# First attention with operands padded to 32 rows and columns, three one-bank max buffers, and a score step that uses the row groups of the same-numbered max step

## The chip, the core and the metric

The kernel runs on one core of a Trainium2 chip. A core has TensorE (matrix products; the trace keeps its weight loads apart, as PEld), VectorE (DVE), ScalarE (ACT), GpSimd (POOL), and the queue of SyncE (SP), which issues the transfers here. Each engine works through its own list in order, and they meet at semaphores. Results of matmuls go to PSUM, which has eight banks of 512 float32 numbers in each of 128 partitions. The metric is the device time of the whole program in microseconds. Smaller is better.

## The reference

The program is a chain of four attention and four feed-forward layers on 2048 tokens of 128 numbers. The change lies in the first attention and in the stage that loads the input. With 16 heads of 8 numbers, that layer computes

```python
qkv = (x @ Wqkv.T + bqkv).reshape(B, H, S, 3 * hd)     # S = 2048, hd = 8, H = 16
q, k, v = jnp.split(qkv, 3, axis=-1)
scores = jnp.einsum('bhsd,bhtd->bhst', q, k) / math.sqrt(hd)
vals = jnp.einsum('bhst,bhtd->bhsd', jax.nn.softmax(scores, axis=-1), v)
```

so there are 16 score matrices of 2048 by 2048, each from products over only 8 numbers.

## The kernel before

The layer runs in `l0_attend`. Queries and keys are split in a rounded part and a rest (`hi`, `lo`), written to a DRAM buffer (`place`, L457), and read back head by head (`load`, L466, 24 transfers) so that each head stands in four row groups: partitions 0 to 23, 32 to 55, 64 to 87 and 96 to 119, each with a quarter of the keys. The 24 rows are 3 products of 8 numbers. A 25th row holds the maximum of each query, so that the score matmul subtracts it.

The work is cut in 32 units (a head and half of its queries) of 16 steps. On TensorE, step g has three parts:

- `max` (L309): two matmuls of 128 queries against 512 keys, each in one row group of a pair. They fill the two banks of one `mx` buffer, of which there are two. VectorE reduces both banks with one 1024-wide instruction (L428) and then frees the buffer.
- `scores` (L328): two matmuls of 512 queries against 128 keys, again in one pair of row groups. They belong to a step 21 places earlier than the max (`LEAD0`), since the maxima must first be known. Each goes to one of three one-bank `st` buffers. ScalarE exponentiates each with a 512-wide instruction (L408).
- `values` (L345), in every second step: four products of 128 by 9 numbers (8 of v and a one) with the exponentials of two earlier steps, in four column groups. In the trace each is two matmuls, so eight in all.

The two steps from one block of values to the next are called a pair here, 8 to a unit and 256 in all. Which row groups a step uses is set by `max_step` and `score_step`:

```python
        return u, 2 * a + b % 2, b // 2          # max_step: pair of row groups b // 2
        return u, b % 2, 1 - b // 2, a           # score_step: pair 1 - b // 2
```

Here b is the step number modulo 4. Because the score step lags by 21, that is by 1 modulo 4, the score matmuls that stand behind the max matmuls with b = 1 are those with b = 0. So in the first step of a pair the max matmuls use one pair of row groups and the score matmuls the other; in the second step both use the same.

Once in a unit ScalarE copies the finished sums out (L395), for which the next block of values waits, and TensorE turns them by a matmul with a selection matrix (`ot`, L313), which takes an `mx` buffer as well. The projections of q and k come first (L293), that of v for tokens 0 to 511 right behind them, and the other three of v (L298, L299) between the first max steps. The first 21 steps have no scores.

Of the kernel before, what the change touches and what calls it, by code (L numbers as in the profile page):

```python
# [15 lines left out]
P = 128  # L16
D = 128
# [61 lines left out]
def load_stage(nc, x_dram, X, ident, ones, sems):  # L79

    x_loaded, ident_zero, consts_done = sems
    with nc.Block() as block:
        @block.sync
        def _(sp):
            sp.dma_start(X[:, :, :], x_dram.rearrange("b (t p) d -> p (b t) d", p=P)).then_inc(x_loaded, 16)
            sp.wait_ge(x_loaded, 16)

        @block.gpsimd
        def _(pool):
            nc.gpsimd.memset(ident[:, :], 0.0).then_inc(ident_zero, 1)  # L90
            nc.gpsimd.memset(ones[:, :], 1.0).then_inc(ident_zero, 1)
            pool.wait_ge(ident_zero, 2)
            nc.gpsimd.affine_select(out=ident[:, :], in_=ident[:, :], compare_op=ALU.not_equal, fill=1.0,
                                    base=0, pattern=[[-1, P]], channel_multiplier=1).then_inc(consts_done, 1)
            pool.wait_ge(consts_done, 1)
# [87 lines left out]
def l0_attention(nc, W, norm, X, xnT, ident, ones):  # L183
    with ExitStack() as ctx:
        sb, ps, sem = stage_memory(nc, ctx, "l0a")
        vals = sb("vals", [P, H0, D])
        with ExitStack() as actx:
            used = l0_attend(nc, actx, W, norm, xnT, vals, ones)
        with ExitStack() as octx:
            token_major_out(nc, octx, "l0o", W, W["L0_attn_Wo"], W["L0_attn_bo"], vals, X, ident, ones, used)  # L190
# [12 lines left out]
BUF0, MX0, ST0, PT0 = 3, 2, 3, 6  # L203
# [3 lines left out]
def l0_attend(nc, ctx, W, norm, xnT, vals, ones):  # L207
# [27 lines left out]
    V = sb("V", [P, H0, J0, HD0 + 1])  # L235
    QS = sb("QS", [P, BUF0, S], F32R)
    KS = sb("KS", [P, BUF0, KPG0 * P], F32R)
    mpair = sb("mpair", [P, 2, TILES0, 2])
# [4 lines left out]
    mx = ps("mx", [P, MX0, 2, CW])  # L243
    st = ps("st", [P, ST0, CW])
# [4 lines left out]
    parts_out = [sem(f"parts_out{c}") for c in range(NC)]  # L249
    heads_in = [sem(f"heads_in{i}") for i in range(BUF0)]  # L250
    ks_set, v_set, v_done, ov_zeroed = sem("ks_set"), sem("v_set"), sem("v_done"), sem("ov_zeroed")
# [11 lines left out]
    def score_step(g):  # L263
        u, s = divmod(g, STEPS0)
        a, b = divmod(s, 4)
        return u, b % 2, 1 - b // 2, a

    def tasks_of(g):
        out = []
        if g < ALL:  # L270
            out.append(("max", g))
        if g in (2, 4, 6):
            out.append(("v", g // 2))
        u, s = divmod(g - LEAD0, STEPS0)
        if s == 7 and 1 <= u <= UNITS0:
            out.append(("ot", u - 1))
        return out

    plan = [[("qk", c) for c in range(NC)] + [("v", 0)]] + [tasks_of(g) for g in range(END)]
    slot = {key: n for n, key in enumerate(key for tasks in plan for key in tasks)}  # L280

    with nc.Block() as block:
        @block.tensor
        def _(pe):
            def mx_task(key):
# [4 lines left out]
                o = mx[:, n % MX0, :, :]  # L290
                if kind == "qk":
                    for j in range(2):
                        last = nc.tensor.matmul(o[:, j, :], Wt[:, j, :], xnT[:, i * CW:(i + 1) * CW],  # L293
                                                start=True, stop=True)
                elif kind == "v":
                    for t in range(TPC):
                        at = slice((TPC * i + t) * P, (TPC * i + t + 1) * P)
                        nc.tensor.matmul(o[:, 0, t * D:(t + 1) * D], xnT[:, at], Wt[:, 2, :], start=True, stop=False)  # L298
                        last = nc.tensor.matmul(o[:, 0, t * D:(t + 1) * D], ones[0:1, 0:P], bv[0:1, :],  # L299
                                                start=False, stop=True)  # L300
                elif kind == "max":
                    u, tile, pair = max_step(i)
                    h, half = divmod(u, 2)
                    if i % (2 * STEPS0) == 0:
                        pe.wait_ge(heads_in[h % BUF0], 16 * LOADS0 * (h // BUF0 + 1))
                    for e in range(2):
                        r = slice(32 * (2 * pair + e), 32 * (2 * pair + e) + R0)
                        q = QS[r, h % BUF0, half * HALF0:(half + 1) * HALF0].rearrange("r (k i) -> r i k", i=TILES0)
                        last = nc.tensor.matmul(o[:, e, :], q[:, tile, :], KS[r, h % BUF0, :], start=True, stop=True)  # L309
                else:  # L310
                    pe.wait_ge(o_copied, i + 1)
                    for j in range(TPC):
                        last = nc.tensor.matmul(o[:, 0, 32 * j:32 * (j + 1)], osb[:, i % 2, j * P:(j + 1) * P],  # L313
# [3 lines left out]
            def scores(g):  # L317
                u, qc, pair, a = score_step(g)
                h, half = divmod(u, 2)
                if g % STEPS0 == 0:  # L320
                    pe.wait_ge(m_placed[u % 2], 16 * GR0 * (u // 2 + 1))
                for e in range(2):
                    b = 2 * g + e
                    if b >= ST0:
                        pe.wait_ge(exp_done, b - ST0 + 1)
                    r = slice(32 * (2 * pair + e), 32 * (2 * pair + e) + R0 + 1)
                    at = half * HALF0 + qc * CW
                    nc.tensor.matmul(st[:, b % ST0, :], KS[r, h % BUF0, a * P:(a + 1) * P], QS[r, h % BUF0, at:at + CW],  # L328
                                     start=True, stop=True).then_inc(st_full, 1)

            def values(k):
                u, n = divmod(k, QUADS0)
                pe.wait_ge(exp_done, 4 * (k + 1))
                if n == 0:
                    if u == 0:
                        pe.wait_ge(ov_zeroed, 1)
                    else:
# [26 lines left out]
        def _(act):  # L364
# [4 lines left out]
            def fill(c):  # L369
                n = slot[("qk", c)]  # L370
                act.wait_ge(mx_full, n + 1)
                if c >= 2:
                    act.wait_ge(split, c - 1)
                nc.scalar.activation(full[:, c % 2, 0, :], mx[:, n % MX0, 0, :], ACT.Identity,
                                     bias=scaled_bias[:, :], scale=scale).then_inc(full_done, 1)
                nc.scalar.activation(full[:, c % 2, 1, :], mx[:, n % MX0, 1, :], ACT.Identity,
                                     bias=bias[:, 1:2]).then_inc(full_done, 1)
                act.wait_ge(full_done, 2 * (c + 1))
                act.sem_inc(mx_free[n % MX0], 1)
                nc.scalar.activation(hi[:, :, c * CW:(c + 1) * CW], full[:, c % 2, :, :], ACT.Copy).then_inc(rounded, 1)  # L380

            def fill_v(i):
# [3 lines left out]
                                     mx[:, n % MX0, 0, :].rearrange("p (t j c) -> p t j c", t=TPC, c=HD0),  # L386
# [12 lines left out]
            act.wait_ge(v_set, 1)  # L399
            for i in range(NC):  # L400
                fill_v(i)
            for g in range(ALL):
                if g >= PT0:
                    act.wait_ge(pv_done, (g - PT0) // 2 + 1)
                for e in range(2):
# [9 lines left out]
        def _(dve):  # L415
            nc.vector.memset(ov[:, :], 0.0).then_inc(ov_zeroed, 1)
# [5 lines left out]
            for key in slot:  # L422
                kind, i = key
                n = slot[key]
                if kind == "max":
                    u, tile, pair = max_step(i)
# [6 lines left out]
                    if i % STEPS0 == STEPS0 - 1:  # L433
                        if u >= 2:
                            dve.wait_ge(m_placed[u % 2], 16 * GR0 * (u // 2))
                        nc.vector.tensor_tensor(mrow[:, u % 2, :], mpair[:, u % 2, :, 0], mpair[:, u % 2, :, 1],
                                                ALU.max).then_inc(m_done, 1)
                elif kind == "ot":
                    h, half = divmod(i, 2)
                    dve.wait_ge(mx_full, n + 1)  # L440
                    o = mx[:, n % MX0, 0, 0:32 * TPC].rearrange("p (j q c) -> p j q c", q=2, c=16)
# [8 lines left out]
        @block.gpsimd  # L450
        def _(pool):
            nc.gpsimd.memset(KS[:, :, :].bitcast(F32), -1.0).then_inc(ks_set, 1)
            nc.gpsimd.memset(V[:, :, :, :], 1.0).then_inc(v_set, 1)

        @block.sync
        def _(sp):
            def place(c):  # L457
                at = slice(c * CW, (c + 1) * CW)
                sp.wait_ge(rounded, c + 1)
                sp.dma_start(parts[0, :, :, at].rearrange("i p s -> p i s"), hi[:, :, at].bitcast(F32)  # L460
                             ).then_inc(parts_out[c], 16)
                sp.wait_ge(split, c + 1)
                sp.dma_start(parts[1, :, :, at].rearrange("i p s -> p i s"), lo[:, :, at].bitcast(F32)
                             ).then_inc(parts_out[c], 16)

            def load(h):  # L466
                sp.wait_ge(parts_out[h // TPC], 32)
                if h >= BUF0:
                    sp.wait_ge(st_full, 4 * STEPS0 * (h - BUF0 + 1))
# [11 lines left out]
            sp.wait_ge(ks_set, 1)  # L481
# [1677 lines left out]
def program(nc, W, x, out):  # L2159
    with ExitStack() as ctx:  # L2160
# [5 lines left out]
        load_stage(nc, x, X, ident, ones, (sem("x_loaded"), sem("ident_zero"), sem("consts_done")))  # L2166
        W["loads"] = Loads(sem("weights_loaded"))
        norm_sems = norm_semaphores(sem)
        for r, i in enumerate(range(8)):
# [3 lines left out]
            if i == 0:  # L2173
                l0_attention(nc, W, norm, X, xnT, ident, ones)
# [83 lines left out]
```

## Time and profile before

| what | us |
|---|---|
| median of 3 runs (3782.7 to 3792.18) | 3783.51 |
| the profiled execution, its own time | 3783.76 |
| its span, first to last instruction | 3782.0 |
| first max matmul | 49.27 |
| first score matmul | 91.78 |
| end of the last values of this attention | 1269.98 |

Times in the trace are counted from the first instruction. The profiled execution is 0.25 us above the median, and 1.8 us of it lie outside the span. The granted clock is a share of the full 2.4 GHz: 0.50 is 1.2 GHz.

### The profile page before, as it was taken

The page shows a single profiled execution, that of the slowest core. Times are in us where ns is not written, and L with a number is a line of the kernel's source. Part 1 is how long each engine was busy: PE and PEld are TensorE (multiplying, and loading weights), DVE is VectorE, ACT ScalarE, POOL GpSimd, SP SyncE. Part 2 cuts the span into 40 slices and gives each one's busy share as a digit, 9 for nine tenths or more (in the row PEclk, how much of TensorE's full clock was granted, in tenths as well). Part 3 has the DMA queues.
Part 4 walks back from the last instruction along what each step waited for, and adds up shares of the span by engine and source line. Part 5 has one row for each costly group of instructions (what it writes and reads, how often), then busy time and mean ns, then how long its engine had stood idle before and what let it go on. Part 6 is the DMA issues. An engine that isn't in the chain of part 4 may idle for free. (4 is left out here: it accounts for less than half of the span.)

```text
span 3782.0 us, 40627 instructions
## 1 busy us (share of the span) xinstructions
PE 3351.0 (89%) x14344; PEld 1691.4 (45%) x14344; DVE 2344.3 (62%) x4243; ACT 1438.6 (38%) x2536; POOL 797.2 (21%) x621
## 2 busy tenths in 40 slices
PE   5999999999999879999999999999999756566799
PEld 2333333333333445555555555555554332344577
DVE  4555555555555157777777777777774567666554
ACT  1444444444444314444444444444444221100253
POOL 0000000000000014444444444444444000144100
PEclk6555555555555579999999999999999858555599
DMA  4111111111110041111111111111110000000000
GB/s 89 11 11 12 22 12 11 15 18 12 11 11 1 7 101 23 34 29 33 34 29 29 31 30 34 34 34 34 34 34 1 11 6 2 0 1 1 28 1 12
DMA packets 71887, 83.96 MB, mean 22 GB/s; under 512 B 26358, under 2 KB 61868, under 8 KB 65196
## 3 DMA queue, kind: packets, MB, share of 16 engines
q1 hardware_dynamic: 71684, 81.36, 11.5%
q8 instruction: 114, 1.87, 0.2%
q14 instruction: 89, 0.73, 0.1%
HBM read 25.10 MB, written 5.24 MB: 8 GB/s over the span
## 5 line engine op out<-in xcount | busy, mean ns | idle before, releaser
L428 DVE TENSOR_REDUCE l0s_mpair<-l0s_mx 128x1 f32<-128x1024 f32 x512 | 626.9, 1224 | 520.9 <-PE l0s_mx L309 486.3
L914 ACT ACTIVATE l1a_PT<-l1a_st 128x512 f32<-128x512 f32 x1024 | 604.8, 598 | 876.7 <-PE l1a_st L823 869.9
L931 DVE TENSOR_REDUCE l1a_m<-l1a_aux 128x1 f32<-128x512 f32 x1024 | 673.4, 686 | 186.9 <-PE l1a_aux L786 171.6
L408 ACT ACTIVATE l0s_PT<-l0s_st 128x512 f32<-128x512 f32 x1024 | 534.0, 597 | 642.3 <-PE l0s_st L328 642.3
L882 POOL TENSOR_TENSOR l1a_acc<-l1a_acc,l1a_PT 128x1024 f32<-128x1024 f32 x224 | 556.3, 2483 | 715.3 <-ACT l1a_PT L914 715.3
L328 PE MATMUL l0s_st<-l0s_QS,l0s_KS 25*128 25x512 f32 x1024 | 531.8, 753 | 4.2 <-ACT l0s_PT L408 4.2
L345 PE MATMUL l0s_ov<-l0s_PT,l0s_V 128*9 128x512 f32 x2048 | 485.1, 1040 | 39.1 <-ACT l0s_osb L395 35.5
L836 PE MATMUL l1a_ov<-l1a_PT,l1a_V 128*64 128x512 f32 x2048 | 512.1, 622 | 0.0
L821 PE MATMUL l1a_st<-l1a_QA,l1a_KA 128*128 128x512 f32 x1024 | 451.1, 441 | 2.4 <-issue 2.3
L823 PE MATMUL l1a_st<-l1a_QB,l1a_KB 65*128 65x512 f32 x1024 | 413.5, 404 | 0.0
L786 PE MATMUL l1a_aux<-l1a_KA,l1a_QA 128*128 128x512 f32 x1024 | 404.6, 437 | 6.9 <-DMA l1a_QA<-l1a_lo 5.4
L986 DVE TENSOR_TENSOR l1a_acc<-l1a_acc,l1a_PT 128x1024 f32<-128x1024 f32 x224 | 316.9, 1415 | 68.5 <-ACT l1a_PT L914 56.6
L309 PE MATMUL l0s_mx<-l0s_KS,l0s_QS 24*128 24x512 f32 x1024 | 318.8, 723 | 27.3 <-DMA l0s_KS<-qk_parts 17.1
L309 PEld LDWEIGHTS l0s_mx<-l0s_KS,l0s_QS 24*128 24x128 f32 x1024 | 133.0, 322 | 452.0 <-issue 431.7
L328 PEld LDWEIGHTS l0s_st<-l0s_QS,l0s_KS 25*128 25x128 f32 x1024 | 217.1, 292 | 193.2 <-ACT l0s_PT L408 156.3
L862 POOL MEMSET l1a_KB<- 1x4096 f32 x1 | 3.5, 3504 | 1338.1 <-POOLq L138 1338.1
L786 PEld LDWEIGHTS l1a_aux<-l1a_KA,l1a_QA 128*128 128x128 f32 x1024 | 200.7, 196 | 178.2 <-DVE l1a_m L931 113.3
L821 PEld LDWEIGHTS l1a_st<-l1a_QA,l1a_KA 128*128 128x128 f32 x1024 | 197.3, 193 | 96.9 <-issue 53.9
L836 PEld LDWEIGHTS l1a_ov<-l1a_PT,l1a_V 128*64 128x64 f32 x2048 | 127.4, 139 | 251.5 <-issue 195.9
L823 PEld LDWEIGHTS l1a_st<-l1a_QB,l1a_KB 65*128 65x128 f32 x1024 | 197.3, 193 | 50.0 <-issue 13.4
L972 DVE SCALAR_TENSOR_TENSOR top_X<-l1a_aux,l1a_rinv,top_X 128x128 f32<-128x128 f32 x256 | 72.1, 344 | 52.5 <-PE l1a_aux L808 51.8
L345 PEld LDWEIGHTS l0s_ov<-l0s_PT,l0s_V 128*9 128x9 f32 x2048 | 33.7, 95 | 153.5 <-ACT l0s_PT L408 139.3
(348 smaller groups left out, 3147.7 us busy)
## 6 DMA issues: line engine op xcount, KB each, us to landing
l1a_KA<-l1a_hi SPq DMA_DIRECT2D x32, 512.0 KB, 7.5
l0s_QS<-qk_parts SPq DMA_DIRECT2D x192, 64.0 KB
l1a_QA<-l1a_hi SPq DMA_DIRECT2D x16, 512.0 KB, 4.6
l1a_QA<-l1a_lo SPq DMA_DIRECT2D x16, 512.0 KB, 4.2
l1a_QB<-l1a_hi SPq DMA_DIRECT2D x16, 512.0 KB, 4.6
l1a_KB<-l1a_lo SPq DMA_DIRECT2D x16, 512.0 KB, 6.5
l0s_KS<-qk_parts SPq DMA_DIRECT2D x192, 16.0 KB
l3f_w<-in_L_ffn_w SPq DMA_DIRECT2D x3, 792.0 KB
```

Of the source, the lines that this page charges most:

```text
L309: last = nc.tensor.matmul(o[:, e, :], q[:, tile, :], KS[r, h % BUF0, :], start=True, stop=True)
L328: nc.tensor.matmul(st[:, b % ST0, :], KS[r, h % BUF0, a * P:(a + 1) * P], QS[r, h % BUF0, at:at + CW], start=True, stop=True).then_inc(st_ ...
L345: last = nc.tensor.matmul(ov[col:col + HD0 + 1, :], V[:, u // 2, KPG0 * (2 * pair + e) + a, :], PT[:, g % PT0, e, :], start=(n == 0), stop ...
L408: nc.scalar.activation(PT[:, g % PT0, e, :], st[:, b % ST0, :], ACT.Exp).then_inc(exp_done, 1)
L428: nc.vector.tensor_reduce(mpair[:, u % 2, tile, pair:pair + 1], mx[:, n % MX0, :, :].rearrange("p e k -> p (e k)"), axis=AX.X, op=ALU.max) ...
L786: last = nc.tensor.matmul(o, QA[:, h % 3, q * P:(q + 1) * P], KA[:, h % 3, c * CW:(c + 1) * CW], start=True, stop=True)
L821: nc.tensor.matmul(st[:, u % ST1, :], KA[:, h % 3, kt * P:(kt + 1) * P], QA[:, h % 3, qc * CW:(qc + 1) * CW], start=True, stop=False)
L823: last = nc.tensor.matmul(st[:, u % ST1, :], KB[:, h % 2, kt * P:(kt + 1) * P], QB[:, h % 2, qc * CW:(qc + 1) * CW], start=False, stop=True)
L836: last = nc.tensor.matmul(ov[HD1 * (qc % 2):HD1 * (qc % 2) + HD1, qc // 2, :], V[:, h % 2, kt, :], PT[:, g % PT_SLOTS, (qc % 2) * CW:(qc % ...
L882: nc.gpsimd.tensor_tensor(acc[:, h % 2, 1, :], first, PT[:, g % PT_SLOTS, :], ALU.add).then_inc(added_pool, 1)
L914: nc.scalar.activation(PT[:, g % PT_SLOTS, (u % 2) * CW:(u % 2 + 1) * CW], st[:, u % ST1, :], ACT.Exp).then_inc(exp_done, 1)
L931: nc.vector.tensor_reduce(m4[:, b, q, c:c + 1], src, axis=AX.X, op=ALU.max).then_inc(aux_read, 1)
```

## The change

The operands that had 24, 25 or 9 rows or columns stand in 32. `QS` is cleared to 0 and `KS` to -1 once, `V` is cleared and its ninth column set to 1, all in the loading stage (before, `KS` and `V` were set at the start of the attention, and `V` was 9 wide). Score matmuls read 32 rows, of which 7 are products with zero; value matmuls write 32 columns. Max matmuls still read 24 rows.

`mx` has three buffers of one bank, so each of a step's two max matmuls has its own buffer, its own wait and its own 512-wide reduction. `st` has two buffers of two banks, so a step's scores get one 1024-wide exponential. All projections of v stand behind max steps 16 to 19. The first head is loaded as soon as its own 128 tokens are in DRAM. And `score_step` gives the pair of row groups `b // 2`.

```diff
+            nc.gpsimd.memset(V[:, :, :, :], 0.0).then_inc(v_zeroed, 1)
+            pool.wait_ge(v_zeroed, 1)
+            nc.gpsimd.memset(V[:, :, :, HD0:HD0 + 1], 1.0).then_inc(consts_done, 1)
+            pool.wait_ge(consts_done, 2)
+
+        @block.vector
+        def _(dve):
+            nc.vector.memset(QS[:, :, :].bitcast(F32), 0.0)
+            nc.vector.memset(KS[:, :, :].bitcast(F32), -1.0)
...
-BUF0, MX0, ST0, PT0 = 3, 2, 3, 6
+BUF0, MX0, ST0, PT0 = 3, 3, 2, 6
...
-    mx = ps("mx", [P, MX0, 2, CW])
-    st = ps("st", [P, ST0, CW])
+    mx = ps("mx", [P, MX0, CW])
+    st = ps("st", [P, ST0, 2, CW])
...
-        return u, b % 2, 1 - b // 2, a
+        return u, b % 2, b // 2, a
...
+        if LEAD0 - 5 <= g < LEAD0 - 1:
+            out.append(("v", g - LEAD0 + 5))
         if g < ALL:
-            out.append(("max", g))
-        if g in (2, 4, 6):
-            out.append(("v", g // 2))
+            out += [("max", 2 * g), ("max", 2 * g + 1)]
...
+                    r = slice(32 * (2 * pair + e), 32 * (2 * pair + e) + R0)
+                    q = QS[r, h % BUF0, half * HALF0:(half + 1) * HALF0].rearrange("r (k i) -> r i k", i=TILES0)
+                    last = nc.tensor.matmul(o, q[:, tile, :], KS[r, h % BUF0, :], start=True, stop=True)
...
+                if g >= ST0:
+                    pe.wait_ge(exp_done, g - ST0 + 1)
                 for e in range(2):
-                    b = 2 * g + e
-                    if b >= ST0:
-                        pe.wait_ge(exp_done, b - ST0 + 1)
-                    r = slice(32 * (2 * pair + e), 32 * (2 * pair + e) + R0 + 1)
+                    r = slice(32 * (2 * pair + e), 32 * (2 * pair + e) + 32)
...
-                        last = nc.tensor.matmul(ov[col:col + HD0 + 1, :], V[:, u // 2, KPG0 * (2 * pair + e) + a, :],
+                        last = nc.tensor.matmul(ov[col:col + 32, :], V[:, u // 2, KPG0 * (2 * pair + e) + a, :],
...
-                for e in range(2):
-                    b = 2 * g + e
-                    act.wait_ge(st_full, b + 1)
-                    nc.scalar.activation(PT[:, g % PT0, e, :], st[:, b % ST0, :], ACT.Exp).then_inc(exp_done, 1)
+                act.wait_ge(st_full, g + 1)
+                nc.scalar.activation(PT[:, g % PT0, :, :], st[:, g % ST0, :, :], ACT.Exp).then_inc(exp_done, 1)
...
-                    nc.vector.tensor_reduce(mpair[:, u % 2, tile, pair:pair + 1],
-                                            mx[:, n % MX0, :, :].rearrange("p e k -> p (e k)"),
+                    nc.vector.tensor_reduce(mquad[:, u % 2, tile, 2 * pair + e:2 * pair + e + 1], mx[:, n % MX0, :],
                                             axis=AX.X, op=ALU.max).then_inc(reduced, 1)
...
-            place(0)
-            place(1)
+            place(0, slice(0, P))
             load(0)
-            place(2)
-            place(3)
+            place(0, slice(P, CW))
             load(1)
+            place(1, slice(CW, 2 * CW))
             load(2)
+            place(2, slice(2 * CW, 3 * CW))
+            place(3, slice(3 * CW, 4 * CW))
```

On TensorE, in the middle of the stage, a pair before reads as follows (L309 is a max matmul, L328 a score, L345 a value; what a row waits for stands in brackets, with the number of the buffer):

```order
L309 MATMUL l0s_mx<-l0s_KS,l0s_QS 128x512 [waits l0s_mx_free0]
L309 MATMUL l0s_mx<-l0s_KS,l0s_QS 128x512
L328 MATMUL l0s_st<-l0s_QS,l0s_KS 128x512 [waits l0s_exp_done] x2
L309 MATMUL l0s_mx<-l0s_KS,l0s_QS 128x512 [waits l0s_mx_free1]
L309 MATMUL l0s_mx<-l0s_KS,l0s_QS 128x512
L328 MATMUL l0s_st<-l0s_QS,l0s_KS 128x512 [waits l0s_exp_done] x2
L345 MATMUL l0s_ov<-l0s_PT,l0s_V 9x512 [waits l0s_exp_done]
L345 MATMUL l0s_ov<-l0s_PT,l0s_V 9x512 x3
```

And a pair of the changed kernel, in the same place (L313 is the max, L331 the score, L347 the value):

```order
L313 MATMUL l0s_mx<-l_KS,l_QS 128x512 [waits l0s_mx_free1]
L313 MATMUL l0s_mx<-l_KS,l_QS 128x512 [waits l0s_mx_free2]
L331 MATMUL l0s_st<-l_QS,l_KS 128x512 [waits l0s_exp_done]
L331 MATMUL l0s_st<-l_QS,l_KS 128x512
L313 MATMUL l0s_mx<-l_KS,l_QS 128x512 [waits l0s_mx_free0]
L313 MATMUL l0s_mx<-l_KS,l_QS 128x512 [waits l0s_mx_free1]
L331 MATMUL l0s_st<-l_QS,l_KS 128x512 [waits l0s_exp_done]
L331 MATMUL l0s_st<-l_QS,l_KS 128x512
L347 MATMUL l0s_ov<-l0s_PT,l_V 32x512 [waits l0s_exp_done]
L347 MATMUL l0s_ov<-l0s_PT,l_V 32x512 x3
```

The order of the matmuls is the same. The waits have moved: the second max step's two matmuls now wait apart, and the fourth max matmul waits for the buffer that the first one of the same pair filled (buffer 1 here), while the scores wait once a step.

On the transfer queue (SP) the first head's loads come behind two short writes now; this is how the queue began before:

```order
L460 DMA qk_parts<-l0s_hi 128x2x512
L463 DMA qk_parts<-l0s_lo 128x2x512
L460 DMA qk_parts<-l0s_hi 128x2x512
L463 DMA qk_parts<-l0s_lo 128x2x512
L474 DMA l0s_QS<-qk_parts 8x16x128
```

and so it begins now:

```order
L456 DMA qk_parts<-l0s_hi 128x2x128
L456 DMA qk_parts<-l0s_lo 128x2x128
L468 DMA l_QS<-qk_parts 8x16x128
L471 DMA l_KS<-qk_parts 8x4x128
```

The rest of the first 512 tokens is written behind the 24 transfers of that load, and tokens 1024 to 2047 behind the loads of heads 1 and 2.

## Rows read from the trace of the kernel before

**Rows 1.** The page: granted clock in tenths of full speed, 40 slices
```profile
PEclk6555555555555579999999999999999858555599
```

**Rows 2.** Windows: length, PE, PEld, DVE, ACT, POOL busy us, clock, DMA share, GB/s
```profile
300.00:1100.00 800.00, 751.21 (x2946) 247.73 (x2942) 434.73 (x410) 371.59 (x715) 0.00 (x0) 0.50 0.13 15
1384.10:1421.60 37.50, 37.22 (x63) 18.05 (x63) 36.38 (x61) 3.20 (x2) 4.53 (x1) 0.50 0.50 105
1434.00:1600.00 166.00, 162.97 (x711) 92.21 (x710) 128.13 (x181) 73.44 (x120) 74.86 (x30) 1.00 0.14 29
```

**Rows 3.** Timeline of one ordinary pair of steps: start us, duration us
```profile
600.21 0.82 PE L309 MATMUL l0s_mx<-l0s_KS,l0s_QS 24*128 24x512 f32 x2
600.22 0.79 PE L328 MATMUL l0s_st<-l0s_QS,l0s_KS 25*128 25x512 f32 x2
600.81 0.62 PE L309 MATMUL l0s_mx<-l0s_KS,l0s_QS 24*128 24x512 f32 x2
601.07 2.60 DVE L428 TENSOR_REDUCE l0s_mpair<-l0s_mx 128x1 f32<-128x1024 f32 x2 [1.55 <-PE l0s_mx L309]
601.16 2.07 ACT L408 ACTIVATE l0s_PT<-l0s_st 128x512 f32<-128x512 f32 x4 [2.07 <-PE l0s_st L328]
601.24 1.36 PE L328 MATMUL l0s_st<-l0s_QS,l0s_KS 25*128 25x512 f32 x2
601.81 0.28 PEld L328 LDWEIGHTS l0s_st<-l0s_QS,l0s_KS 25*128 25x128 f32 x1 [0.67 <-ACT l0s_PT L408]
602.53 1.90 PE L345 MATMUL l0s_ov<-l0s_PT,l0s_V 128*9 128x512 f32 x8
604.36 0.82 PE L309 MATMUL l0s_mx<-l0s_KS,l0s_QS 24*128 24x512 f32 x2
```

**Rows 4.** Timeline, TensorE, a pair that waits for the copy out
```profile
608.50 0.82 PE L309 MATMUL l0s_mx<-l0s_KS,l0s_QS 24*128 24x512 f32 x2
612.16 1.90 PE L345 MATMUL l0s_ov<-l0s_PT,l0s_V 128*9 128x512 f32 x8 [1.27 <-ACT l0s_osb L395]
```

**Rows 5.** Timeline, TensorE, a pair with a turn of the output
```profile
618.14 0.82 PE L309 MATMUL l0s_mx<-l0s_KS,l0s_QS 24*128 24x512 f32 x2
620.33 1.91 PE L313 MATMUL l0s_mx<-l0s_sel,l0s_osb 128*128 128x32 f32 x8 [0.97 <-DVEq L432]
624.72 0.82 PE L309 MATMUL l0s_mx<-l0s_KS,l0s_QS 24*128 24x512 f32 x2
```

**Rows 6.** Timeline, TensorE, the last pairs, without max matmuls
```profile
1262.30 1.90 PE L345 MATMUL l0s_ov<-l0s_PT,l0s_V 128*9 128x512 f32 x8
1266.38 3.60 PE L345 MATMUL l0s_ov<-l0s_PT,l0s_V 128*9 128x512 f32 x16
```

**Rows 7.** Instruction groups of the forms that the change brings
```profile
L931 DVE TENSOR_REDUCE l1a_m<-l1a_aux 128x1 f32<-128x512 f32 x1024 | 673.4, 686 | 186.9 <-PE l1a_aux L786 171.6
L380 ACT ACTIVATE l0s_hi<-l0s_full 128x1024 fp32r<-128x1024 f32 x4 | 4.2, 1056 | 0.5
L453 POOL MEMSET l0s_V<- 128x2304 f32 x1 | 2.0, 2017 | 0.0
```

**Rows 8.** Timeline of the start: loads, first max, v, first scores
```profile
7.61 0.36 SPq L224 DMA_DIRECT2D l0s_W<-in_L_attn_Wqkv  x1
...
29.56 0.30 SPq L474 DMA_DIRECT2D l0s_QS<-qk_parts  x1
...
49.27 1.25 PE L309 MATMUL l0s_mx<-l0s_KS,l0s_QS 24*128 24x512 f32 x4 [17.06 <-DMA l0s_KS<-qk_parts]
...
67.83 0.80 PE L298 MATMUL l0s_mx<-l0s_W,top_xnT 128*128 128x128 f32 x2 [0.26 <-DVEq L432]
74.42 1.50 PE L309 MATMUL l0s_mx<-l0s_KS,l0s_QS 24*128 24x512 f32 x4 [0.70 <-ACTq L389]
...
90.40 0.82 PE L309 MATMUL l0s_mx<-l0s_KS,l0s_QS 24*128 24x512 f32 x2 [0.55 <-DVEq L432]
91.78 0.79 PE L328 MATMUL l0s_st<-l0s_QS,l0s_KS 25*128 25x512 f32 x2
```

More of the change, by code:

```diff
@@ L180, with l0_attention @@
 J0 = D // HD0
-def l0_attention(nc, W, norm, X, xnT, ident, ones):
+def l0_attention(nc, W, norm, X, xnT, ident, ones, V, QS, KS):
     with ExitStack() as ctx:
@@ L277, in tasks_of @@
         return out
-    plan = [[("qk", c) for c in range(NC)] + [("v", 0)]] + [tasks_of(g) for g in range(END)]
+    plan = [[("qk", i) for i in range(2 * NC)]] + [tasks_of(g) for g in range(END)]
     slot = {key: n for n, key in enumerate(key for tasks in plan for key in tasks)}
@@ L289, in mx_task @@
                     pe.wait_ge(mx_free[n % MX0], n // MX0)
-                o = mx[:, n % MX0, :, :]
+                o = mx[:, n % MX0, :]
                 if kind == "qk":
-                    for j in range(2):
-                        last = nc.tensor.matmul(o[:, j, :], Wt[:, j, :], xnT[:, i * CW:(i + 1) * CW],
-                                                start=True, stop=True)
+                    c, j = divmod(i, 2)
+                    last = nc.tensor.matmul(o, Wt[:, j, :], xnT[:, c * CW:(c + 1) * CW], start=True, stop=True)
                 elif kind == "v":
@@ L312, in mx_task @@
                     for j in range(TPC):
-                        last = nc.tensor.matmul(o[:, 0, 32 * j:32 * (j + 1)], osb[:, i % 2, j * P:(j + 1) * P],
+                        last = nc.tensor.matmul(o[:, 32 * j:32 * (j + 1)], osb[:, i % 2, j * P:(j + 1) * P],
                                                 sel[:, :, :], start=True, stop=True)
@@ L448, in _, with place @@
                     ).then_inc(mx_free[n % MX0], 1)
[L450 to L453, printed above, removed]
         @block.sync
         def _(sp):
[L457 to L461, printed above, removed]
+            def place(c, tokens):
                 sp.wait_ge(split, c + 1)
-                sp.dma_start(parts[1, :, :, at].rearrange("i p s -> p i s"), lo[:, :, at].bitcast(F32)
-                             ).then_inc(parts_out[c], 16)
+                for n, part in enumerate((hi, lo)):
+                    sp.dma_start(parts[n, :, :, tokens].rearrange("i p s -> p i s"), part[:, :, tokens].bitcast(F32)
+                                 ).then_inc(parts_out[tokens.start // P], 16)
             def load(h):
-                sp.wait_ge(parts_out[h // TPC], 32)
+                first = 0 if h == 0 else 1 if h < TPC else TPC * (h // TPC)
+                sp.wait_ge(parts_out[first], 32)
                 if h >= BUF0:
-                    sp.wait_ge(st_full, 4 * STEPS0 * (h - BUF0 + 1))
+                    sp.wait_ge(st_full, 2 * STEPS0 * (h - BUF0 + 1))
                 tokens = slice(h * P, (h + 1) * P)
@@ L2173, in program @@
             if i == 0:
-                l0_attention(nc, W, norm, X, xnT, ident, ones)
+                with ExitStack() as first:
+                    sb0, _, _ = stage_memory(nc, first, "l0")
+                    V = sb0("V", [P, H0, J0, 32])
+                    QS = sb0("QS", [P, BUF0, S], F32R)
+                    KS = sb0("KS", [P, BUF0, KPG0 * P], F32R)
+                    load_stage(nc, x, X, ident, ones, V, QS, KS, load_sems)
+                    l0_attention(nc, W, norm, X, xnT, ident, ones, V, QS, KS)
             elif i == 1:
```

79 lines of the change are left out of this document (36 added, 43 removed).

## The prediction

> **What bounds the kernel now.** I read the page's slices first: the attention is slices 2 to 13, about 1200 of the 3782 us, and there the clock stands at 5 tenths; from slice 16 on most slices stand at the upper level [rows 1]. The windows give the numbers: 751.21 of 800 us busy at a granted 0.50 (1.2 GHz), while VectorE works 434.73 and ScalarE 371.59 [rows 2]. So TensorE at 1.2 GHz bounds the stage, and two questions follow: how long a pair of steps takes on it, and whether the clock stays.
>
> One pair lasts from 600.21 to 604.36, that is 4.15 us [rows 3]. The reader should see four parts. At 600.21 four matmuls run together: the max ones and, in the other two row groups, the score ones. At 600.81 the second step's max matmuls follow, and at 601.24 a score matmul in the same groups. The last score waits for an `st` buffer until 601.81. At 602.53, 0.72 us after that weight load, the values start; they take 1.83 us until the next pair. So a pair is 2.32 us of max and score work, 0.53 to 0.57 of it waiting for ScalarE, and 1.83 of values. The values never overlap the rest. One pair in a unit takes longer since the values wait for the copy out (3.66 us to their start instead of 2.32) [rows 4], and one for the turn of the output (6.58 us in all) [rows 5].
>
> **The change, part by part, at the present clock.** *The pair.* The max matmuls end 0.82 us after the start [rows 3]. The reduction starts 0.04 later (601.07 against 601.03) and for 512 numbers takes 0.686 us [rows 7]: 1.55. A freed buffer reaches TensorE about 0.1 later (an estimate: ScalarE's release took 0.05, 601.76 to 601.81, and VectorE first waits for its own result; two 1.225 us reductions show 0.15 between them [rows 3]): 1.65. Before that only three max matmuls can have run, since there are three buffers; the fourth starts its weight load at 1.65. The first step's scores run meanwhile, behind the max matmuls of their own row groups, from 0.60. The second step's scores stand behind the fourth max matmul, but in the other two groups, so they load together with it and the values can start 0.72 later, at 2.37, against 2.32. The wait for `st` has gone (exponentials of two steps before are long done), and a wait for `mx` has come. With 1.83 of values, 4.20. Loading 32 columns instead of 9 is not in the trace for these matmuls: below by nothing, since only the first load of a block is not hidden; above by 0.1, since the weight load of a score with 128 columns took 0.28. I take 0.06: 4.26, or 0.11 more than now. For 246 pairs (256 less the last 10) that is +27 us.
>
> *Copy out.* A 1024-wide activation took 1.056 us [rows 7], so the exponential of the second step, whose matmuls end near 2.44, ends at 3.56; the copy adds about 0.6 and the release 0.1: values at 4.25 instead of 3.66. Beyond the 0.11 counted that is 0.48, 31 times: +15 us. The turn needs a buffer too, freed by the second of four reductions (near 2.4 instead of 2.19, which is 620.33 less 618.14) [rows 5]: +0.2, 32 times, +6 us.
>
> *The last pairs* have no max matmuls. They take 4.08 us now [rows 6], with the wait for `st`; with two double buffers the two score steps follow each other (0.60, then 0.62 less the overlap with the values' start, near 1.2) and a pair takes 1.2 + 1.83, about 3.0: 10 times, -10 us.
>
> *The start.* POOL clears 8192 numbers per partition where it cleared 2304 in 2.017 us [rows 7]: 7.2 us, ending near 9 us, while the next stage could begin at 7.61 when the input had come [rows 8]: +2 us. VectorE's memsets of 7680 numbers lie beside it. The first max came at 49.27, 20 us after the first of its loads was issued, behind and beside 2 MB of other writes; the new order leaves it 0.25 MB ahead. I take -6 us (bounds: 0 and -10, half of those 20 us). From the first max to the first score, 42.5 us pass, of which 21 steps at 1.37 (90.40 to 91.78) are 28.8 and three v tasks the other 13.7, 4.6 each [rows 8]. Now a step is two reductions of 0.686 + 0.15: 1.67. Seventeen such are 28.4; four steps with v go by TensorE at 6.6 (67.83 to 74.42) [rows 8], 26.4. In all 54.8: +12 us. Start: +2 - 6 + 12 = +8.
>
> Sum: 27 + 15 + 6 - 10 + 8 = +46. The profiled execution took 3783.8 us, 0.25 above the median: **3829 us**. The moved tables and the maxima's final reduction (8 by 4 numbers, once a unit) cost nothing: VectorE would be busy 4 x 0.84 = 3.3 of 4.26 us in a pair. This cover is gone only at the upper clock.
>
> A rule that speaks against the change: the Trainium skill (TensorE: Matmul & The Clock Gate, Part 3) says that weight loads and matmuls overlap only in different row groups. Read step by step, it would have the change give up the overlap at 600.21 and gain none, 0.43 us a pair. The trace shows matmuls of neighbouring steps overlapping as well, if their groups differ and no wait stands between, so what the first step loses the second gains; that is the 0 I use.
>
> **Rivals.** *A: the clock rises (chance 0.16).* The clock is 1.00 over 166 us in the second attention, whose operands have 64 to 128 rows and columns, with TensorE 98% busy, and 0.50 over 37.5 us in which 128 by 128 matmuls kept it 99% busy [rows 2]. So busy time alone does not bring it, and the small operands may be what holds it here: 24 rows, 25 rows, 9 columns. The change fills the value matmuls. Against it: the max matmuls keep 24 rows, the pairs have waits in them, and full operands did not lift it at 1384. If it rises for the stage, VectorE bounds a pair with 4 x 0.84 = 3.34 us, and unit for unit (8 x 3.34, and some 3 for copy and turn) 29.7 us stand against 37.0, times 32: -235; with +8 at the start, 3557; 3500 to 3780 if partly. The Trainium skill (TensorE: Matmul & The Clock Gate, Part 1) puts the clock down to how busy the array has been. Taken as busy time, its rule would have the clock up before the change as well; the trace disagrees, at 94% busy and 0.50.
>
> *B: the row groups collide (0.04).* If the second step's scores don't run beside the fourth max matmul, a pair gets one stream of 0.43 us longer (601.24 less 600.81): 256 x 0.43 = +110, 3939. For it: only the first step's overlap is shown, with all four weight loads issued at once.
>
> *C: the pair gets no longer (0.12).* If the release takes 0.05 and the wider load nothing, a pair is 4.15, and with the gain at the start at its bound the sum is 15 + 6 - 10 + 4, +15; with the copy cheaper too, near 0 or below: 3770 to 3798. The point at which it decides is the fourth max matmul's start: at 1.55 after the pair's start or earlier, there is no loss.
>
> **How the numbers follow.** My forecast, slower by pair, copy and start, has 0.68 and by its own bounds 3798 to 3880: the upper end has 0.15 more a pair (+38) and nothing gained in loading. The measurement tells apart 0.3%, 11 us. C has 0.12, of which 0.04 is faster than 3772 and 0.08 within 11 us. A's 0.16 is faster and B's 0.04 slower: faster 0.20, same 0.08, slower 0.72. The range 3772 to 3880 leaves out A and B, 0.20, and holds the rest.
>
> **What would show it.** Right: granted clock 0.50 throughout the stage; pairs near 4.26 us, with TensorE idle for VectorE before the fourth max matmul and not for ScalarE before a score; value matmuls start near 4.25 us after the start of the pairs with the copy; last pairs near 3.0; first score near 100 us. Wrong: a clock row above 0.5 in slices 2 to 12; scores starting 0.4 us behind the fourth max matmul; a first score before 90.

## The result

The changed kernel took 3836.97 us (median of 4 runs, 3832.45 to 3843.34), the kernel before 3786.0 us (4 runs, 3782.7 to 3792.18): 1.0134 times as long, 95% interval 1.0113 to 1.0155. It is slower, by about 51 us where 46 were forecast; 3829 was predicted, counted from the 3783.5 us that the kernel before had then.

The profiled execution took 3832.45 us, its span is 3830.7 us, 48.7 more than before. The page first: the clock in 40 slices (as [rows 1]) and, from its table of groups (busy us, mean ns | idle before and its releaser), the operations of the first attention.

```profile
PEclk6555555555555577999999999999999868555598
...
L430 DVE TENSOR_REDUCE l0s_mquad<-l0s_mx 128x1 f32<-128x512 f32 x1024 | 708.2, 692 | 506.4 <-PE l0s_mx L313 396.2
...
L410 ACT ACTIVATE l0s_PT<-l0s_st 128x1024 f32<-128x1024 f32 x512 | 523.2, 1024 | 677.0 <-PE l0s_st L331 677.0
...
L347 PE MATMUL l0s_ov<-l0s_PT,l_V 128*32 128x512 f32 x2048 | 493.3, 1057 | 56.0 <-ACT l0s_osb L400 50.7
L313 PE MATMUL l0s_mx<-l_KS,l_QS 24*128 24x512 f32 x1024 | 437.3, 813 | 118.0 <-DVEq L433 99.9
...
L331 PE MATMUL l0s_st<-l_QS,l_KS 32*128 32x512 f32 x1024 | 362.3, 704 | 0.4 <-ACT l0s_PT L410 0.3
```

TensorE's idle time stands before max matmuls (118.0 us, nearly all of it released by VectorE's queue) and before values (56.0 us, for the copy out), and hardly any before scores (0.4 us). The wait for ScalarE before a score has gone and one for an `mx` buffer has come. The windows say the same: busy 696.21 of 800 us, where it was 751.21 [rows 2], at the same granted clock.

```profile
300.00:1100.00 800.00, 696.21 (x2824) 215.66 (x2824) 469.78 (x727) 349.33 (x352) 0.00 (x0) 0.50 0.13 14
```

An ordinary pair in the timeline (start us, us), beside [rows 3]:

```profile
592.55 0.82 PE L313 MATMUL l0s_mx<-l_KS,l_QS 24*128 24x512 f32 x3
592.77 0.31 PEld L331 LDWEIGHTS l0s_st<-l_QS,l_KS 32*128 32x128 f32 x2
593.17 0.63 PE L331 MATMUL l0s_st<-l_QS,l_KS 32*128 32x512 f32 x2
593.40 3.20 DVE L430 TENSOR_REDUCE l0s_mquad<-l0s_mx 128x1 f32<-128x512 f32 x4 [1.06 <-PE l0s_mx L313]
593.90 1.02 ACT L410 ACTIVATE l0s_PT<-l0s_st 128x1024 f32<-128x1024 f32 x1 [1.98 <-PE l0s_st L331]
...
594.21 0.81 PE L313 MATMUL l0s_mx<-l_KS,l_QS 24*128 24x512 f32 x1 [0.41 <-DVEq L433]
...
594.21 0.80 PE L331 MATMUL l0s_st<-l_QS,l_KS 32*128 32x512 f32 x2
...
594.95 1.93 PE L347 MATMUL l0s_ov<-l0s_PT,l_V 128*32 128x512 f32 x8
...
596.81 0.82 PE L313 MATMUL l0s_mx<-l_KS,l_QS 24*128 24x512 f32 x3
```

Three max matmuls start at once, TensorE then has nothing to run for 0.41 us, and the fourth starts at 594.21, 1.66 us after the pair's start. Both scores of the second step start in the same moment, in the other two row groups. The values start at 2.40 and take 1.86 us: 4.26 in all.

For the whole stage I took the end of each of the 256 blocks of values from the two timelines. The spacing of two ends is the time of a pair.

| | before | after | difference | forecast |
|---|---|---|---|---|
| ordinary pair, median | 4.147 | 4.266 | +0.119 | +0.11 |
| pair with copy out, median of 30 | 5.49 | 6.13 | +0.64 | +0.59 |
| pair with a turn, median of 30 | 6.59 | 6.92 | +0.33 | +0.31 |
| most of the last pairs | 4.08 | 3.01 | -1.07 | -1.1 |
| first score | 91.78 | 100.05 | +8.3 | +8 |
| first block's end | 98.96 | 107.74 | +8.8 | |
| first to last block's end | 1171.0 | 1208.9 | +37.9 | +38 |
| last block's end to the end of the span | 2512.0 | 2514.0 | +2.0 | 0 |

8.8, 37.9 and 2.0 make the 48.7 us. Divided by kinds, 183 ordinary pairs give +20.3 of the 37.9, 30 with the copy +19.3, 30 with a turn +10.1, and the last 12, which come after the max work, -11.8.

### The profile page after: what moved, and what is told of

It reads as the page before. It is cut to its first block and busy times, and to the rows that moved or that the text cites. A ratio compares the mean times of both kernels' runs of the same rounds, so it can differ in the third digit from the quotient of the medians.

```text
span 3830.7 us, 41143 instructions
## 1 busy us (share of the span) xinstructions
PE 3320.0 (87%) x14344; PEld 1661.8 (43%) x14344; DVE 2431.1 (63%) x4756; ACT 1429.8 (37%) x2024; POOL 800.4 (21%) x621
## 3 DMA queue, kind: packets, MB, share of 16 engines
q1 hardware_dynamic: 72228, 81.36, 11.6%
q8 instruction: 114, 1.87, 0.2%
## 5 line engine op out<-in xcount | busy, mean ns | idle before, releaser
L430 DVE TENSOR_REDUCE l0s_mquad<-l0s_mx 128x1 f32<-128x512 f32 x1024 | 708.2, 692 | 506.4 <-PE l0s_mx L313 396.2
L410 ACT ACTIVATE l0s_PT<-l0s_st 128x1024 f32<-128x1024 f32 x512 | 523.2, 1024 | 677.0 <-PE l0s_st L331 677.0
L347 PE MATMUL l0s_ov<-l0s_PT,l_V 128*32 128x512 f32 x2048 | 493.3, 1057 | 56.0 <-ACT l0s_osb L400 50.7
L313 PE MATMUL l0s_mx<-l_KS,l_QS 24*128 24x512 f32 x1024 | 437.3, 813 | 118.0 <-DVEq L433 99.9
L313 PEld LDWEIGHTS l0s_mx<-l_KS,l_QS 24*128 24x128 f32 x1024 | 168.9, 308 | 718.2 <-issue 423.3
L331 PE MATMUL l0s_st<-l_QS,l_KS 32*128 32x512 f32 x1024 | 362.3, 704 | 0.4 <-ACT l0s_PT L410 0.3
L331 PEld LDWEIGHTS l0s_st<-l_QS,l_KS 32*128 32x128 f32 x1024 | 151.6, 293 | 18.0 <-ACT l0s_PT L410 13.3
L347 PEld LDWEIGHTS l0s_ov<-l0s_PT,l_V 128*32 128x32 f32 x2048 | 52.4, 140 | 171.2 <-ACT l0s_PT L410 152.5
```

The costliest lines, as they stand in the source:

```text
L313: last = nc.tensor.matmul(o, q[:, tile, :], KS[r, h % BUF0, :], start=True, stop=True)
L331: last = nc.tensor.matmul(st[:, g % ST0, e, :], KS[r, h % BUF0, a * P:(a + 1) * P], QS[r, h % BUF0, at:at + CW], start=True, stop=True)
L347: last = nc.tensor.matmul(ov[col:col + 32, :], V[:, u // 2, KPG0 * (2 * pair + e) + a, :], PT[:, g % PT0, e, :], start=(n == 0), stop=(n = ...
L410: nc.scalar.activation(PT[:, g % PT0, :, :], st[:, g % ST0, :, :], ACT.Exp).then_inc(exp_done, 1)
L430: nc.vector.tensor_reduce(mquad[:, u % 2, tile, 2 * pair + e:2 * pair + e + 1], mx[:, n % MX0, :], axis=AX.X, op=ALU.max).then_inc(reduced, 1)
```

## The experiments

Experiments 1 to 4 ran beside a kernel before of 3786.31 us (median of 7), the others beside one of 3787.62 us (median of 9). Each ratio is to that.

### 1. The changed kernel with the old row groups

```diff
-        return u, b % 2, b // 2, a
+        return u, b % 2, 1 - b // 2, a
```

> The changed kernel with the score step's row groups as before (1 - b // 2), nothing else undone. My theory: matmuls of neighbouring steps overlap if their row groups differ. With the old groups the second step's scores stand in the row groups of the fourth max matmul, which waits for VectorE, so they come one stream of 0.43 us behind it: a pair of steps 4.69 us instead of 4.26, the pair with the turn hardly longer (its scores stand behind the turn either way); 0.43 x 224 = +96 us against the changed kernel, about 3930. Rival: overlap counts only within a step, as if read step by step. Then the old groups give back an overlap in each pair and the kernel gets faster than the changed one, by up to 0.43 x 256 = 110 us. Third: the row groups don't matter, since the wait for VectorE sets the pair: 4.26 and 3837.

Measured: 3926.38 us, ratio 1.0373 (1.0356 to 1.039), 90 us more than the changed kernel. The ordinary pair takes 4.69 us. The second step of one in the timeline:

```profile
602.73 0.81 PE L313 MATMUL l0s_mx<-l_KS,l_QS 24*128 24x512 f32 x1 [0.43 <-DVEq L433]
...
602.74 1.24 PE L331 MATMUL l0s_st<-l_QS,l_KS 32*128 32x512 f32 x2
```

The two scores take 1.24 us here and 0.80 in the changed kernel, since one of them shares its row group with the late max matmul and follows it. The 0.43 us of rival B are real here. They are paid when the second step's scores stand in the groups of its own max matmuls and the fourth of these is late. The first step gains nothing in exchange: its scores (601.09, 0.79) are done long before anything needs them.

### 2. The kernel before with the new row groups

```diff
-        return u, b % 2, 1 - b // 2, a
+        return u, b % 2, b // 2, a
```

> The kernel before with the new row groups (b // 2) alone. My theory: its fourth score waits for the exponential of the first, and the new groups put the first step's scores one stream (0.43) behind the max matmuls instead of beside them, so the exponential and with it the fourth score come 0.4 us later: a pair 4.56 instead of 4.15, about +90 to +100 us, 3880. Rival: the row groups give their overlap across steps here too and cost nothing: 3786. Rival 2: they gain, since the second step's max and score matmuls are now in different groups: below 3786.

Measured: 3867.19 us, ratio 1.0212 (1.0195 to 1.0229), +81 us. The pair takes 4.53 us:

```profile
602.28 0.83 PE L309 MATMUL l0s_mx<-l0s_KS,l0s_QS 24*128 24x512 f32 x4
...
602.90 1.05 PE L328 MATMUL l0s_st<-l0s_QS,l0s_KS 25*128 25x512 f32 x3
...
604.27 0.79 PE L328 MATMUL l0s_st<-l0s_QS,l0s_KS 25*128 25x512 f32 x1 [0.32 <-ACT l0s_PT L408]
...
604.99 1.90 PE L345 MATMUL l0s_ov<-l0s_PT,l0s_V 128*9 128x512 f32 x8
```

All four max matmuls run together, the first scores start 0.62 us after the pair's start instead of 0.01 [rows 3], so ScalarE is later with them, and the last score, which needs one of three `st` buffers, starts at 1.99 instead of 1.60. So the same line costs 81 us with the old buffers and saves 90 with the new ones. What decides is which matmul waits late: with the old buffers a score that waits for the exponential of an earlier one, with the new ones a max matmul.

### 3. The changed kernel without the padding

The sums' bank is also cleared once at the start, since the values now write only 9 of each 32 rows.

```diff
-                    r = slice(32 * (2 * pair + e), 32 * (2 * pair + e) + 32)
+                    r = slice(32 * (2 * pair + e), 32 * (2 * pair + e) + R0 + 1)
...
-                        last = nc.tensor.matmul(ov[col:col + 32, :], V[:, u // 2, KPG0 * (2 * pair + e) + a, :],
+                        last = nc.tensor.matmul(ov[col:col + HD0 + 1, :], V[:, u // 2, KPG0 * (2 * pair + e) + a, 0:HD0 + 1],
```

> The changed kernel with the operands unpadded again: score matmuls read 25 rows, value matmuls 9 columns of the 32-wide V (ov cleared once). Buffers, waits, row groups, loads as in the changed kernel. My theory: the padding costs only the wider weight load at the start of a block of values, 0 to 0.1 us a pair, so 0 to -25 us against the changed kernel, the estimate -12. Rival: the padding is worth something, because at the end of the stage the granted clock was 1.00 for 6.8 us in the changed kernel and it was not in the kernel before; then this kernel is some 3 us slower there and the clock stays at 0.50 to the end of the values.

Measured: 3835.49 us, ratio 1.0126 (1.0109 to 1.0143). The pairs take 4.22 instead of 4.27 and the stretch from the first block to the last is 7.7 us shorter, but the medians differ by 1.5 us only, within their uncertainty: in this one the first score came 3.2 us later in the profile, for a reason of the start that is told below, and the rest of the program took 8 us more (2522 us from the last block's end, where it was 2514). The wider weight loads thus cost about 0.04 us a pair, which the stage shows and the whole time doesn't settle. The clock of the last pairs is another matter; it comes below.

### 4. A reduction of half the width

Here VectorE reduces only 256 of the 512 numbers.

```diff
-                    ... mx[:, n % MX0, :],
+                    ... mx[:, n % MX0, 0:256],
```

> The changed kernel, but each reduction reads 256 of its 512 columns (so the maxima are those of half the keys). VectorE's reduction becomes about 0.42 us instead of 0.69. My theory: the pair waits for the first reduction before its fourth max matmul, so it gets shorter by the whole 0.27: 4.00 us, 256 x 0.26 = 67 us less, about 3770. Rival: the pair is set by TensorE itself, or by a wait that the trace gives to another engine: 4.26 stays, 3837. Rival 2: the denser work lifts the granted clock in the stage; then far below 3700.

Measured: 3763.51 us, ratio 0.9937 (0.992 to 0.9953). The reduction took 425 ns instead of 692, 0.27 less, and the pair 4.00 instead of 4.27, 0.27 less as well. The fourth max matmul starts at 1.39:

```profile
602.23 0.82 PE L313 MATMUL l0s_mx<-l_KS,l_QS 24*128 24x512 f32 x3
...
603.62 0.31 PEld L313 LDWEIGHTS l0s_mx<-l_KS,l_QS 24*128 24x128 f32 x1 [0.86 <-DVEq L433]
```

What the reduction lost in time, the pair lost in full. VectorE isn't the bound by its busy time (469.78 of 800 us); the wait for a single reduction in the middle of each pair is what sets it. The pairs with a turn took 6.57 instead of 6.92, and the lead, from the first max to the first score, 45.8 instead of 54.1.

### 5. The copy out two steps earlier

ScalarE's copy goes ahead of the first exponential of the pair instead of behind the second.

```diff
-                if s == 3 and u >= 1:
+                if s == 1 and u >= 1:
```

> The changed kernel with the copy out of the sums moved ahead on ScalarE: behind the exponential of step 1 of the next unit instead of step 3. My theory: the copy comes late because it stands behind the exponential of the step whose values wait for it. ScalarE is idle when the last values end, so the copy is done 0.7 us into the pair and the values don't wait: the 30 pairs of 6.13 us become 4.27, 30 x 1.86 = -56 us, near 3781. Rival: the copy must wait for the values anyway and pushes the next exponentials back, so the loss moves to another pair: 3837.

Measured: 3772.92 us, ratio 0.996 (0.9945 to 0.9975), 64 us less than the changed kernel. The pairs with the copy take 4.27 us, like the others; the copy runs while TensorE does the max and score work:

```profile
619.54 0.60 ACT L400 ACTIVATE l0s_osb<-l0s_ov 128x512 f32<-128x512 f32 x1 [0.77 <-PE l0s_ov L347]
...
620.75 1.02 ACT L410 ACTIVATE l0s_PT<-l0s_st 128x1024 f32<-128x1024 f32 x1 [0.61 <-PE l0s_st L331]
```

ScalarE waits again between the two. The stage from the first block to the last is 65.6 us shorter: thirty pairs of 1.86 less are 56 us, and the other 9.7 lie in the last twelve pairs, where the clock stayed up, as told at the end.

### 6. The kernel before with the copy early and the turn moved

The turn (`ot`) stands at the head of step 6, behind a block of values and ahead of the max matmuls, instead of behind those of step 7.

```diff
+        u, s = divmod(g - LEAD0, STEPS0)
+        if s == 6 and 1 <= u <= UNITS0:
+            out.append(("ot", u - 1))
...
-        if s == 7 and 1 <= u <= UNITS0:
-            out.append(("ot", u - 1))
...
-                if s == 3 and u >= 1:
+                if s == 1 and u >= 1:
```

> The kernel before with two moves: the copy out behind the exponential of step 1, and the turn at the head of step 6, right behind a block of values, instead of within step 7. My theory: the 31 pairs of 5.49 us become 4.15 (-41 us), and the 30 of 6.59 lose the wait for a max buffer, some 0.6 (-18 us): near 3727, faster than both kernels. Rival: the turn's own 1.9 us and its change of the array's use cost the same wherever it stands: only the -41, 3745. Rival 2: no gain, 3786.

Measured: 3727.9 us, ratio 0.9842 (0.9828 to 0.9855): the fastest full kernel here, 60 us under before and 109 under the change. The pairs with the copy take 4.15, those with a turn 6.00 instead of 6.59, since the turn now follows the values at once:

```profile
626.27 1.90 PE L345 MATMUL l0s_ov<-l0s_PT,l0s_V 128*9 128x512 f32 x8
628.09 1.78 PEld L313 LDWEIGHTS l0s_mx<-l0s_sel,l0s_osb 128*128 128x128 f32 x8 [1.70 <-issue]
628.09 1.92 PE L313 MATMUL l0s_mx<-l0s_sel,l0s_osb 128*128 128x32 f32 x8
...
629.94 0.82 PE L309 MATMUL l0s_mx<-l0s_KS,l0s_QS 24*128 24x512 f32 x2
```

The window of the stage:

```profile
300.00:1100.00 800.00, 799.29 (x3103) 268.56 (x3099) 458.25 (x434) 391.93 (x752) 0.00 (x0) 0.50 0.13 15
```

TensorE is busy 99.9% of 800 us, and the granted clock stays at 0.50.

### 7. Denser pairs, with and without the padding

Was rival A out of reach only because of the waits? Four runs, each of a single execution, so their times can't be compared to a fraction of a per cent. Two reduce 8 of 512 numbers; two more multiply and reduce only 64 of 512 keys in the max step. One of each is padded, the other has the operands of experiment 3.

```diff
-                    ... mx[:, n % MX0, :],
+                    ... mx[:, n % MX0, 0:8],
```

> The changed kernel, but each reduction reads only 8 of 512 columns (the maxima are those of 8 keys in each 512). My theory of waits: a reduction of some 0.16 us frees the buffer 0.53 earlier, the pair becomes 3.75 at the present clock, near 3700. The question is the clock: padded operands had it at 1.00 in the last pairs, which took 3.0 us, and never in pairs of 4.0 us or more. If density counts, pairs of 3.75 may lift it: then parts of the stage at 1.00, below 3650. If it takes the absence of the 24-row max matmuls, it stays at 0.50.

> The same short reductions (8 of 512 columns) with operands unpadded (25 rows, 9 columns). Theory that the padding counts for the clock once the work is dense: the clock stays at 0.50 to the end of the values here whatever it does in the padded twin, pair 3.71, near 3690. Rival, busy time alone counts: the clock does the same as in the padded twin.

```diff
-                    last = nc.tensor.matmul(o, q[:, tile, :], KS[r, h % BUF0, :], start=True, stop=True)
+                    last = nc.tensor.matmul(o[:, 0:64], q[:, tile, :], KS[r, h % BUF0, 0:64], start=True, stop=True)
...
-                    ... mx[:, n % MX0, :],
+                    ... mx[:, n % MX0, 0:64],
```

> The changed kernel (padded), but each max matmul and each reduction covers 64 of the 512 keys of its row group, so the maxima are those of an eighth of the keys and the max work is nearly gone from the stage. A pair then is near 3.2 us at the present clock, almost as dense as the last pairs (3.0), in which the padded kernels had the granted clock at 1.00. Theory: dense, padded pairs lift the clock, and lose it again at the long pairs of a unit: parts of the stage at 1.00, below 3500. If the clock stays: 256 x 1.0 us less than the changed kernel, near 3570.

> The same max work (64 of 512 keys) with operands unpadded (25 rows, 9 columns). If the padding is what lifts the clock in dense pairs, this one stays at 0.50 through the stage, pair near 3.2, 3560 to 3570. If density alone does it, it does what its padded twin does.

Measured: 3701.07 and 3698.79 us with pairs of 3.74 and 3.70; 3612.01 and 3596.82 us with pairs of 3.41 and 3.37. The third missed its expectation (3.2 a pair): the reductions of 64 numbers still come one every 0.34 us (1.34 for four), so the fourth max matmul starts 0.82 after the pair's start, the values 0.72 later, and they take 1.87. These are windows of the third, in the stage and in its last pairs, and then of the last pairs of the fourth:

```profile
300.00:1000.00 700.00, 654.01 (x3013) 229.30 (x3013) 171.34 (x777) 356.44 (x377) 0.00 (x0) 0.50 0.14 15
1063.30:1070.10 6.80, 4.62 (x34) 1.35 (x28) 0.00 (x0) 5.16 (x6) 0.00 (x0) 1.00 0.00 0
```

```profile
1050.00:1080.80 30.80, 27.74 (x113) 6.97 (x113) 0.43 (x2) 16.70 (x18) 0.00 (x0) 0.50 0.00 1
```

None of the four gets the upper clock while there is max work. In the last pairs the two padded ones have it for a part of the time, and the two unpadded ones not until their values have ended.

## Why the prediction was right

**The pair, +27.** The steps came as worked out: three max matmuls at once, the fourth at 1.66 us (forecast 1.65), both scores of the second step beside it, the values at 2.40 (2.37) and 4.26 in all. The experiments divide the 0.12: about 0.04 is the padding (4.22 without it; weight loads of the values 140 ns instead of 95), and the rest is the wait for one reduction, which experiment 4 moves one for one. The forecast counted it for 246 pairs. The mean of the ordinary pairs rose by 0.111 us (the median by 0.119), and 243 times 0.111 are 27 us.

**Copy out, +15.** The order of ScalarE's work was the cause, as said: the second exponential, now one 1024-wide instruction, and the copy behind it.

```profile
601.08 0.83 PE L313 MATMUL l0s_mx<-l_KS,l_QS 24*128 24x512 f32 x3
...
603.68 1.02 ACT L410 ACTIVATE l0s_PT<-l0s_st 128x1024 f32<-128x1024 f32 x1 [0.24 <-PE l0s_st L331]
604.61 0.59 ACT L400 ACTIVATE l0s_osb<-l0s_ov 128x512 f32<-128x512 f32 x1
...
605.34 1.94 PE L347 MATMUL l0s_ov<-l0s_PT,l_V 128*32 128x512 f32 x8 [1.79 <-ACT l0s_osb L400]
```

The values start 4.26 us after the pair's start (forecast 4.25; before 3.66 [rows 4]), about 0.53 beyond what an ordinary pair gained, 30 times: 16. Experiment 5 takes the whole wait away, in the changed kernel, by moving one copy.

**The turn, +6.** It starts 2.49 us after the pair's start (613.96 less 611.47) where 2.4 was forecast; 0.23 beyond the ordinary pair, 30 times: 7. That it waits for the second reduction is borne out by experiment 4, where it starts at 2.14.

**The last pairs, -10.** 3.01 us each (1307.15 to 1310.16) for most, less for two at the upper clock (1.66 and 2.36), 5.03 for the one that waits for a copy: -11.8 over twelve. The four terms, 27 + 15 + 6 - 10, were 38; 27 + 16 + 7 - 12 came. That the sum fits to a tenth is luck: copy and turn cost about 2 us more than forecast, and the two pairs at the upper clock, which nobody had forecast, gave about as much back.

**The start, +8.** +2 for the load stage: it ended at 9.56 instead of 7.61, behind POOL's memset.

```profile
1.56 6.93 POOL L95 MEMSET l_V<- 128x8192 f32 x1
2.09 5.18 DVE L102 MEMSET l_QS<- 128x6144 f32 x1 [2.09 <-issue]
...
8.54 0.53 POOL L97 MEMSET l_V<- 128x256 f32 x1
...
9.56 0.36 SPq L232 DMA_DIRECT2D l0s_W<-in_L_attn_Wqkv  x1
...
45.96 1.21 PE L313 MATMUL l0s_mx<-l_KS,l_QS 24*128 24x512 f32 x3 [16.61 <-DMA l_KS<-qk_parts]
...
100.05 1.24 PE L331 MATMUL l0s_st<-l_QS,l_KS 32*128 32x512 f32 x2
```

+12 for the lead: 54.1 us from the first max to the first score instead of 42.5, +11.6. The cause is as worked out, steps of two reductions each: with the shorter reductions of experiment 4 the lead fell to 45.8.

-6 for the new order of transfers is the term that was mis-sized. In this profile it looks right: from 49.27 [rows 8] and 1.95 of load stage the first max came to 45.96, -5.3. But the profiled execution is the fastest of its four, 4.5 us under their median, and its start isn't typical. The eight kernels of experiments 1, 3, 4, 5 and 7 begin with the same instructions, and in each the load stage ends at 9.55 or 9.56 as here. In seven of their profiles the first write of q and k is issued at 27.94 to 28.20, where it was 26.28 here, and the first max comes at 48.89 to 51.10; only the last one of experiment 7 has the 26.28 as well, and its first max at 47.04. So in seven of the eight the time gained by the first max is 0.1 to 2.3 us, not 5.3. Not all of the shortfall belongs to the new order. Before, the first write was issued at 25.32, and the first max came 23.95 us later; now it comes 19.68 us later in this profile and 20.70 to 22.91 in the eight. The order thus gave back 4.3 us here and 1.0 to 3.3 there; the rest is when the first write is issued, 1.0 us later than before in two profiles and 2.6 to 2.9 in seven. The timelines of the kernel before, of the changed kernel and of experiment 1:

```profile
25.32 0.39 SPq L460 DMA_DIRECT2D qk_parts<-l0s_hi  x1
```

```profile
26.28 0.39 SPq L456 DMA_DIRECT2D qk_parts<-l0s_hi  x1
```

```profile
28.20 0.39 SPq L456 DMA_DIRECT2D qk_parts<-l0s_hi  x1
...
48.89 1.21 PE L313 MATMUL l0s_mx<-l_KS,l_QS 24*128 24x512 f32 x3 [17.63 <-DMA l_KS<-qk_parts]
```

With 1 to 2 us instead of 6 the forecast would have been 3833 or 3834, and the median is 3837; 2.5 us of the 8 between forecast and median are the kernel before itself, 3783.5 then and 3786.0 here. The 2.0 us in the rest of the program were not forecast either. Nothing of the change lies there. In the twelve profiles of this document that part lasts 2512 to 2524 us, and 2512.0, 2515.1 and 2519.9 in the three kernels with the old buffers, so 2.0 is within what it varies by from one profile to another. Why the first write is 1.9 us earlier in two of the nine profiles stays open.

**The weighed rule.** The Trainium skill (TensorE: Matmul & The Clock Gate, Part 3) has weight loads overlap with running matmuls only in different row groups. It says nothing of steps; to read it step by step was the prediction's own doing, and spoke for another 0.43 us a pair. The trace sides with the sum: matmuls of neighbouring steps in different groups overlap, and where the late matmuls share a group (experiment 1) the pair is 0.42 us longer. For the loads the trace differs from the page: the first step's scores load their weights at 592.77, while the max matmuls in the same row groups, begun at 592.55, still run by the ends that the trace gives. What waits, until 593.17, is their matmuls.

**The rivals.** *A, the clock rises:* it did not in any stretch with max work. With the old operands TensorE was busy 99.9% of the time at 0.50 (experiment 6), and padded, with pairs of 3.41 us, 93% of the time at 0.50 (experiment 7). No kernel here had both padding and a stage without waits, and none filled the 24 rows of the max matmuls, so whether either would have lifted the clock stays open. *B, the groups collide:* not in the changed kernel, but in experiment 1. *C, no longer pair:* the point that decides it, the fourth max matmul at 1.55 or earlier, was missed by 0.11 us. Experiment 4 reaches 1.39 and is then faster than before, though its pairs with the copy still take longer (5.86 against 5.49). The prediction's range also leaves out the 0.04 of C below 3772, which it doesn't say: it holds 0.76, not 0.80.

## What to carry to other kernels

Before splitting a double buffer into single ones, count which instruction gets the first freed one and when: here the fourth of four writers had to wait for one whole reduction, 0.41 us of idle TensorE in each ordinary pair, while VectorE was busy 59% of the time. Choose the row groups so that the matmul that starts late has groups of its own; the same line cost 81 us with one set of buffers and saved 90 with another. And where a copy or a turn that only happens once a unit stands behind other work of its engine, look at the pair that waits for it: moving both by a step or two made the kernel before 1.6% faster, while the whole change made it 1.3% slower.

## What the runs showed of the hardware

The clock in the last pairs had not been expected. In the changed kernel it rose to 1.00 at 1285.7 us, when TensorE had been doing padded scores and values alone, in pairs of 3.0 to 3.5 us. It fell to 0.50 at 1292.5, towards the end of a wait of 2.26 us for a copy out. For the next 23 us TensorE was busy all the time, with the same work and one turn, at 0.50; the clock rose again at 1316.4, as the last values ended:

```profile
1286.30:1292.90 6.60, 4.04 (x26) 1.08 (x24) 0.00 (x0) 6.20 (x7) 0.00 (x0) 0.97 0.00 1
1293.00:1316.00 23.00, 23.00 (x96) 6.40 (x96) 0.43 (x2) 11.74 (x12) 0.00 (x0) 0.50 0.00 1
```

Without padding (experiment 3) the same stretch stays at 0.50 to the end of the values:

```profile
1285.00:1312.00 27.00, 24.75 (x104) 6.39 (x100) 0.43 (x2) 14.16 (x15) 0.00 (x0) 0.50 0.00 1
```

With the padding and the early copy (experiment 5) there is no such wait, and it stays up for 27.3 us, from 1235.7 to 1263.0, with TensorE busy 88% of them; the last values end at 1255.0:

```profile
1235.40:1262.70 27.30, 24.08 (x159) 10.30 (x152) 0.86 (x4) 19.66 (x24) 0.00 (x0) 0.99 0.01 3
```

All six padded kernels here had the upper clock within the last pairs, and none of the six without padding had it before their values ended. So in these last pairs the padding is what the kernels with and without the upper clock differ in. Whether the rows of the scores or the columns of the values did it, no run separates, and the 23 us at 0.50 above were padded too. With max work no kernel had the upper clock, padded or not, down to 3.37 us a pair; why, and whether the whole stage could be lifted, stays open.
